# Top-6 routing on one Trainium2 core: a token table from one-hot products and gathered rows, in place of rows scattered into zeroed expert slots

**Profiler page.** How to read it: one execution, slowest core, us unless ns; L and a number is a source line. 1 busy time by engine, 2 the same in 40 slices (tenths; PEclk the granted TensorE clock), 3 DMA queues, 4 the chain that set the end, 5 groups by cost and what they waited for, 6 DMA issues and landing times. The chain is left out here.

```text
span 6092.7 us, 79079 instructions
## 1 busy us (share of the span) xinstructions
PE 5182.1 (85%) x25900; PEld 3051.3 (50%) x25900; DVE 4330.2 (71%) x8814; ACT 2803.0 (46%) x5994; POOL 3320.3 (54%) x1922
## 2 busy tenths in 40 slices
PE   6667777777656999999899899999989989996977
PEld 2222222222214666666555466666655555554755
DVE  5999999999996777777433377778753336662349
ACT  5666666666663555555211255555531113331233
POOL 5999989989984444444111244444421117775424
PEclk8888888888867999999999999999999999998988
DMA  5555545555541111111111111111111125444756
GB/s 131 128 119 128 139 116 131 129 126 129 126 105 52 41 44 45 44 41 47 56 52 54 54 34 34 34 33 35 33 54 52 52 93 161 137 127 113 209 179 193
DMA packets 502556, 550.10 MB, mean 90 GB/s; under 512 B 73121, under 2 KB 402805, under 8 KB 498052
## 3 DMA queue, kind: packets, MB, share of 16 engines
q1 hardware_dynamic: 465348, 523.66, 31.7%
q10 hardware_dynamic: 9152, 19.19, 0.9%
q0 software_dynamic: 27648, 2.19, 0.4%
HBM read 395.86 MB, written 218.35 MB: 101 GB/s over the span
## 5 line engine op out<-in xcount | busy, mean ns | idle before, releaser
L607 POOL TENSOR_TENSOR db<-durep,brep 128x2048 f32<-128x2048 f32 x256 | 1160.8, 4535 | 165.2 <-DVE p_h L514 155.5
L1096 POOL TENSOR_TENSOR rn<-n,mhalf 128x16 f32<-128x16 f32 x128 | 375.1, 2931 | 1080.1 <-DVE n L1054 1080.1
L466 ACT ACTIVATE p_h<-dlrep,am 128x512 f32<-128x512 f32 x1024 | 704.0, 691 | 209.9 <-DVE hh L525 178.5
L321 PE MATMUL p_acc<-hh,fold 128*32 128x512 f32 x2048 | 351.2, 765 | 512.8 <-DVE hh L525 512.0
L514 DVE TENSOR_TENSOR_SCAN p_h<-p_h,hlast,db 128x512 f32<-128x512 f32 x576 | 717.4, 1276 | 0.0
L938 ACT ACTIVATE probT<-p_t 128x512 f32<-128x512 f32 x256 | 152.9, 597 | 818.2 <-PE p_t L855 818.2
L525 DVE TENSOR_TENSOR hh<-p_h,crep 128x512 f32<-128x512 f32 x768 | 515.0, 671 | 0.0
L800 PE MATMUL p_qk<-wqkv,hT 128*128 128x512 f32 x1024 | 488.4, 600 | 2.5 <-DVE rot_sin L1048 1.6
L1855 POOL DMA_INDIRECT dispatched<-xe,idx x384 | 395.5, 1030 | 130.7 <-issue 113.0
L1390 POOL TENSOR_TENSOR grstd<-grstd,mhalf 128x4 f32<-128x4 f32 x32 | 32.6, 1019 | 789.9 <-DVE grstd L1317 789.9
L868 PE MATMUL p_o<-probT,v 128*64 128x128 f32 x4096 | 406.0, 279 | 12.5 <-DVE probT L1031 7.3
(11 more groups left out here) (257 smaller groups left out, 11813.4 us busy)
## 6 DMA issues: line engine op xcount, KB each, us to landing
dlrep<-delta_rows SPq DMA_DIRECT2D x256, 256.0 KB
durep<-drive_rows SPq DMA_DIRECT2D x256, 256.0 KB
ew<-in_L_ffn_w SPq DMA_DIRECT2D x192, 176.0 KB
brep<-bc_rows SPq DMA_DIRECT2D x64, 256.0 KB
crep<-bc_rows SPq DMA_DIRECT2D x64, 256.0 KB
delta_rows<-dl SPq DMA_DIRECT2D x64, 256.0 KB
drive_rows<-du SPq DMA_DIRECT2D x64, 256.0 KB
hx<-stream SPq DMA_DIRECT2D x256, 64.0 KB, 1.9
```

Of the source, the lines that this page charges most:

```text
L321: ins = pe.matmul(p_acc[32 * j:32 * j + 32, :], fold[:], hh[s % 2][:, j], start=False, stop=(g == NG - 1), skip_group_check=True)
L466: act.activation(p_h[:, (i % BANKS) * CH:(i % BANKS + 1) * CH], dlrep[use % 2][:, j], ACT.Exp, scale=am[:, q, j, g:g + 1]).then_inc(s_ex, 1)
L607: pool.tensor_tensor(out=db[s % 2][:], in0=durep[use % 2][:], in1=brep[c % 2][:, g:g + 1, :].to_broadcast([P, 4, CH]), op=ALU.mult).then_i ...
L1096: pool.tensor_tensor(out=rn[k][:], in0=n2[k][:], in1=mhalf[:], op=ALU.pow).then_inc(s_rn, 1)
```

**Timings so far.**

| what | us |
|---|---|
| median of 3 runs | 6097.39 |
| profiled execution, its own time | 6094.44 |
| span of the profile | 6092.7 |
| whole span: PE / DVE / ACT / POOL busy | 5182.1 / 4330.2 / 2803.0 / 3320.3 |
| routing, 5050 to 5560 us (510 us): PE / DVE / ACT / POOL busy | 448.01 / 322.01 / 149.66 / 398.29 |
| experts, 5590 to 5815 us (225 us): PE / DVE / ACT / POOL busy | 191.92 / 68.87 / 44.37 / 98.72 |
| granted TensorE clock, routing and experts | 0.97 and 0.98 |

**Reference program.**

```python
scores = jax.nn.softmax(xf @ gate_w.T, axis=-1)
_, idx = jax.lax.top_k(scores + gate_b, K)                 # K = 6 of E = 64
weights = jnp.take_along_axis(scores, idx, axis=1)
flat_e = idx.reshape(-1); order = jnp.argsort(flat_e); se = flat_e[order]
counts = jnp.bincount(flat_e, length=E); starts = jnp.cumsum(counts) - counts
pos = jnp.arange(T * K) - starts[se]; tok = order // K
xb = jnp.zeros((E, CAP, D)).at[se, pos].set(xf[tok], mode='drop')   # CAP = 128
h = silu(einsum('ecd,eid->eci', xb, w1)) * einsum('ecd,eid->eci', xb, w3)
yb = jnp.einsum('eci,edi->ecd', h, w2)
y = zeros.at[tok].add(yb[se, min(pos, CAP - 1)] * weight * (pos < CAP))
z = silu(xf @ ws1.T) * (xf @ ws3.T) @ ws2.T                # shared expert
return y + z
```

**Modification.** Routing stores each normalised row with its scores once, in token order. For each chunk VectorE makes two sets of one-hot vectors from the slot numbers (which expert, which place in it), ScalarE scales the expert's one-hots by the token's number in two parts, and TensorE multiplies and sums them over 24 products, so that a table of 64 experts by 128 places collects token numbers. One last product joins the two parts and turns the table; two index tables stay in SBUF. GpSimd has no indirect store in routing any more; in the experts stage it gathers each expert's 128 rows by the table, six experts ahead, and scatters the results as before. The turned rows have two buffers. The order of TensorE's and VectorE's steps within a chunk is changed. The zeroing of slots in the attention layer is gone.

```diff
 attention():
-            def clear_slots(n): ...
-                if l == 0 and now and t % (NT // NZ) == 0:
-                    clear_slots(t // (NT // NZ))
 route():
-    xT = sb("rxT", [P, DH, CH])
+    xT = [sb(f"rxT{k}", [P, DH, CH]) for k in range(2)]
 # SyncE
             def store_norm(f):
                 sp.wait_ge(s_ln, f + 1)
-                sp.dma_start(tiles(xn1_d[f * CH:(f + 1) * CH, :]),
-                             xe[f % NX3][:, :, 0:D]).then_inc(s_sxn[f % NX3], 16)
+                sp.wait_ge(s_sc, f + 1)
+                sp.dma_start(tiles(xe_d[f * CH:(f + 1) * CH, :]), xe[f % NX3][:]).then_inc(s_sxn[f % NX3], 16)
 # TensorE
+            def invert(c):
+                if c + 1 < NC:
+                    pe.wait_ge(s_lsub, c + 2)
+                else:
+                    pe.wait_ge(s_sl, c + 1)
+                pe.wait_ge(s_oht, c + 1)
+                pe.wait_ge(s_ohp, c + 1)
+                for i in range(CT * TOPK):
+                    ins = pe.matmul(p_inv, oh_t[:, i].rearrange("p a e -> p (a e)"), oh_p[:, i], start=(i == 0),
+                                    stop=(i == CT * TOPK - 1))
+                ins.then_inc(s_inv, 1)
                 shared(c, 0)
                 keys(c, 0)
+                if c > 0:
+                    invert(c - 1)
+                keys(c, 1)
                 shared(c, 1)
                 positions(c)
-                keys(c, 1)
+                keys(c, 2)
                 shared(c, 2)
-                keys(c, 2)
-                keys(c, 3)
                 if c + 1 < NC:
                     turn(c + 1)
+                keys(c, 3)
                 shared_out(c)
             key_sums(NC - 1)
+            invert(NC - 1)
+            pe.wait_ge(s_acc, NC)
+            pe.wait_ge(s_both, 1)
+            pe.matmul(p_l[:, 0:NE], inv[:], both[:], start=True, stop=True).then_inc(s_tab, 1)
 # ScalarE
+            def tokens(c):
+                if c == 0:
+                    act.wait_ge(s_part, 1)
+                else:
+                    act.wait_ge(s_inv, c)
+                act.wait_ge(s_ohe, c + 1)
+                for j in range(CT):
+                    of = slice(j * TOPK, (j + 1) * TOPK)
+                    act.activation(oh_t[:, of, 0], oh_e[:, of], ACT.Copy, scale=float(CT * c + j + 1))
+                act.activation(oh_t[:, :, 1], oh_e[:], ACT.Copy, scale=part[:]).then_inc(s_oht, 1)
+                if c + 1 < NC:
+                    turn(c + 1)
                 if c + 2 < NC:
                     front(c + 2)
-                if c + 1 < NC:
-                    turn(c + 1)
                 keys(c)
                 shared_out(c)
+                tokens(c)
 # VectorE
-                (token numbers into xe, slot numbers into idx, with a wait for the stores of chunk c - 2)
+            def one_hots(c):
+                def wide(t, n):
+                    return t[:, :, 0:TOPK].unsqueeze(3).to_broadcast([P, CT, TOPK, n])
+                dve.wait_ge(s_s8, c + 1)
+                dve.tensor_copy(slot[:], s8[:]).then_inc(s_slot, 1)
+                dve.wait_ge(s_slot, c + 1)
+                dve.tensor_single_scalar(place[:], slot[:], CAP - 1, op=ALU.bitwise_and).then_inc(s_place, 1)
+                dve.wait_ge(s_place, c + 1)
+                dve.tensor_tensor(out=base[:], in0=s8[:], in1=place[:], op=ALU.subtract).then_inc(s_first, 1)
                 if c > 0:
+                    dve.wait_ge(s_inv, c)
+                    dve.wait_ge(s_oht, c)
+                dve.tensor_tensor(out=oh_p[:].rearrange("p (j m) n -> p j m n", j=CT), in0=wide(place, P),
+                                  in1=places[:].unsqueeze(1).unsqueeze(1).to_broadcast([P, CT, TOPK, P]),
+                                  op=ALU.is_equal).then_inc(s_ohp, 1)
+                dve.wait_ge(s_first, c + 1)
+                dve.tensor_tensor(out=oh_e[:].rearrange("p (j m) n -> p j m n", j=CT), in0=wide(base, NE),
+                                  in1=eb[:].unsqueeze(1).unsqueeze(1).to_broadcast([P, CT, TOPK, NE]),
+                                  op=ALU.is_equal).then_inc(s_ohe, 1)
+            def collect(c):
...
+                dve.wait_ge(s_inv, c + 1)
+                dve.tensor_tensor(out=inv[:], in0=p_inv, in1=inv[:], op=ALU.add).then_inc(s_acc, 1)
                 keys(c, 0)
+                if c > 0:
+                    collect(c - 1)
+                keys(c, 1)
                 if c + 1 < NC:
                     normalise(c + 1)
                 shared(c, 1)
-                keys(c, 1)
                 positions(c)
+                keys(c, 2)
                 shared(c, 2)
-                keys(c, 2)
+                one_hots(c)
                 keys(c, 3)
                 if c + 2 < NC:
                     mix(c + 2)
                 rotate(c)
 # GpSimd
-            def dispatch(c, j):
-                for m in range(TOPK):
-                    pool.indirect_dma_start(
-                        out=xb_d, out_offset=bass.IndirectOffsetOnAxis(ap=idx[c % 2][:, j, m:m + 1], axis=0),
...
 experts():
-    EB, U, AHEAD = EI // 2, 8, 4
+    EB, U, AHEAD = EI // 2, 8, 6
-                sp.dma_start(xe[k][:], xb_d[e * CAP:(e + 1) * CAP, :]).then_inc(s_x[k], 16)
+            def gather(e):
+                if e >= U:
+                    pool.wait_ge(s_yb, e - U + 1)
+                pool.indirect_dma_start(out=xe[:, e % U], out_offset=None, in_=xe_d,
+                                        in_offset=bass.IndirectOffsetOnAxis(ap=take[:, e:e + 1], axis=0), bounds_check=T - 1,
+                                        oob_is_err=False).then_inc(s_x[e % U], 16)
+            pool.memset(xe[:], 0.0).then_inc(s_clear, 1)
+            pool.wait_ge(s_clear, 1)
+            for e in range(AHEAD):
+                gather(e)
             for e in range(NE):
                 k = e % U
-                pool.wait_ge(s_idx, e + 1)
+                if e + AHEAD < NE:
+                    gather(e + AHEAD)
                 pool.wait_ge(s_yb, e + 1)
                 if e > 1:
                     pool.wait_ge(s_add[(e - 2) % U], 16 * ((e - 2) // U + 1))
                 pool.indirect_dma_start(... scatter of yb, as before, indices now put[:, e:e + 1] ...)
```

More of the change, by code:

```diff
@@ L74, in program @@
     ssm_out = nc.dram_tensor("ssm_out", [CH + T, D], F32).ap()
-    xb_d = nc.dram_tensor("dispatched", [NE * CAP, EXT], F32).ap()
     x1_d = nc.dram_tensor("x1", [T, D], F32).ap()
-    xn1_d = nc.dram_tensor("xn1", [T, D], F32).ap()
+    xe_d = nc.dram_tensor("rows_and_scores", [T, ROW], F32).ap()
     xt_d = nc.dram_tensor("xn_turned", [NC * P, DH * CH], F32).ap()
@@ L96, in program @@
         zrow = const("zrow", [P, D])
+        take, put = const("take", [P, NE], I32), const("put", [P, NE], I32)
         with nc.cleanup_on_exit(), ExitStack() as ctx:
@@ L103, in program @@
             with nc.cleanup_on_exit(), ExitStack() as ctx:
-                attention(nc, ctx, A, rows, l, ident, identb, mhalf, xb_d)
+                attention(nc, ctx, A, rows, l, ident, identb, mhalf)
             with nc.cleanup_on_exit(), ExitStack() as ctx:
@@ L107, in program @@
         with nc.cleanup_on_exit(), ExitStack() as ctx:
-            route(nc, ctx, A, rows, x_in, ssm_out, xb_d, x1_d, xn1_d, xt_d, y_d, odd_d, kv_d, ident, mhalf, zrow)
+            route(nc, ctx, A, rows, x_in, ssm_out, x1_d, xe_d, xt_d, y_d, odd_d, kv_d, take, put, ident, mhalf, zrow)
         with nc.cleanup_on_exit(), ExitStack() as ctx:
-            experts(nc, ctx, A, xb_d, y_d, odd_d, ident)
+            experts(nc, ctx, A, xe_d, y_d, odd_d, take, put, ident)
         with nc.cleanup_on_exit(), ExitStack() as ctx:
-            final(nc, ctx, A, x1_d, xn1_d, xt_d, y_d, odd_d, kv_d, out_rows, ident, mhalf)
+            final(nc, ctx, A, x1_d, xe_d, xt_d, y_d, odd_d, kv_d, out_rows, ident, mhalf)
 def allocators(nc, ctx, tag=""):
@@ L731, with attention @@
 WLOADS = 19
-def attention(nc, ctx, A, rows, l, ident, identb, mhalf, xb_d):
+def attention(nc, ctx, A, rows, l, ident, identb, mhalf):
     sb, ps, sem = allocators(nc, ctx, f"_{l}")
@@ L758, in attention @@
         ("p_qk", 2 * INNER), ("p_v", INNER), ("p_s", 2 * INNER), ("p_t", 2 * INNER), ("p_o", INNER)))
[L759 to L763, removed]
+    s_w, s_none = (sem(n) for n in ("a_weights", "a_none"))
     s_hx, s_base, s_res, s_out = ([sem(f"a_{n}{k}") for k in range(2)] for n in ("hx", "base", "res", "out"))
@@ L985, in _ @@
                     values(f)
-            if l == 0:
-                act.wait_ge(s_zeroed, 16 * NZ)
         @block.vector
@@ L1077, in _ @@
         def _(pool):
-            if l == 0:
-                pool.memset(slot_zeros[:], 0.0).then_inc(s_zeros, 1)
             def scale_table(f):
@@ L1400, in _, with route @@
                                    op=ALU.add).then_inc(s_rb, 1)
-def route(nc, ctx, A, rows, x_in, ssm_out, xb_d, x1_d, xn1_d, xt_d, y_d, odd_d, kv_d, ident, mhalf, zrow):
```

(135 more changed lines are left out.)

**Effect.** Change in run time: +0.73%.

The changed kernel takes 6141.23 us (median of 8 runs, 6137.64 to 6143.92) against 6097.39 us: ratio 1.0073, 95% interval 1.0062 to 1.0084. The profiled execution spans 6138.9 us, 46.2 us more than before.

| mark | before | after | difference |
|---|---|---|---|
| first slot-position product of routing | 5035.2 | 5038.4 | +3.2 |
| last one | 5514.5 | 5594.4 | +79.9 |
| first transpose of the experts | 5580.92 | 5627.68 | +46.8 |
| last transpose of the experts | 5796.7 | 5842.2 | +45.5 |
| end of the span | 6092.7 | 6138.9 | +46.2 |

A forecast was written before the change was run, and what follows sets the result against it. Routing's pace was taken as TensorE's in-order program with VectorE close behind, the experts as bound by TensorE. Terms in us: 49 (routing) - 31 (hand-over) + 2 - 2 = +18, giving 6115 us, range 6072 to 6135.

The forecast's parts named there:

- The hand-over to the experts: Between routing and experts: TensorE's 48.79 us idle before the first expert's transpose shrinks to some 17 us, 31 us off.
- A new wait of about 4.4 us for kr: In each routing chunk: one-hots delay the rotated keys by 5.9 us, turning TensorE's 2.1 us slack into a 4.4 us stall.
- The chunk at 35.5 us: Routing chunk: 32.0 us, less 2.4 of old waits, plus 1.5 for inversion products and 4.4 of stall, gives 35.5 us.
- 49 us added by routing: Routing stage: about 14 chunks each 3.5 us longer add about 49 us; the last two chunks don't stall.
- The experts, allowed 0 to 8 us more: Experts stage: stays bound by TensorE; gathers joining GpSimd's queue fit with little room, allowed 0 to 8 us.
- Zeroing off the path, worth 0 to 3 us: Zeroing of the slots, now removed: it lay off the path, so dropping it was worth 0 to 3 us.
- The strongest way to the other side: Routing: one-hots fit VectorE's 11 us idle per chunk, chunk stays 32 us, kernel 6067 us; faster by over 0.2% given 0.24.

**Why the prediction was wrong.**

I forecast 6115 us, 6072 to 6135, with slower as the likeliest outcome. The kernel took 6141.2 us against 6097.4 before, slower as forecast but 6 us above the range. The step that failed is the length of a routing chunk: TensorE's clock was taken as unchanged by the new wait, a term put at nothing without a reason, and it cost 2.7 us per chunk.

The main cause of the 44 us is VectorE's work on the one-hots: two comparisons of 3.35 and 1.75 us per chunk in the path that paces it, with the wait of TensorE and the lower clock that follow from them. With the comparisons cut to two columns, and all of TensorE's and ScalarE's added work kept, the changed kernel took 6052.2 us in place of 6141.2. Added alone to the kernel before, they brought it from 6097 to 6175.4 us, but mostly in another way: they stretched one of GpSimd's scattered stores per chunk from 0.98 to over 5 us, and until GpSimd's delay reached the other engines a chunk had grown by 1.4 us only.

- **The hand-over to the experts, forecast 31 us shorter: held.** TensorE's wait for the first expert rows fell from 48.79 to 11.06 us, and from the last position product to the first expert transpose it is 33.1 us less. Some 17 us were allowed for the hand-over that remains, and it took 13.3. Two terms were off in opposite directions: the barrier took 1.7 us where 8 were put, and the clearing with the first gather 8.7 where 6 were put. The last inversion and the table took 2.9, as put.
- **A new wait of about 4.4 us for kr, the rotated keys, in place of 2.1 us of slack: held, 4.28 us, in part by luck.** The terms that the forecast names, 5.9 us more for VectorE, TensorE there 3 us earlier and 2.1 us of slack, make 6.8 us and not 4.4. What they leave out is that VectorE's new work, 5.5 us in the trace, lengthened its way from the shared expert's third gated product to kr by 3.3 us only (12.2 to 15.5): it filled waits of 1.4 us that stood there, and one operation on the keys of 0.7 us had moved ahead. The estimate of the comparisons from the 1.23 us of a 1024-column operation, 3.5 and 1.8 us, measured 3.35 and 1.75. The Trainium skill ("VectorE: DVE Perf Modes", the section on the TRN2 errata) gives (N+151)/0.96 ns for an fp32 add of N columns, which would be 3357 and 1757 ns as an estimate. The trace agrees within 0.4%, though these are comparisons with a bf16 result.
- **The chunk at 35.5 us: failed, it is 37.5 us.** The forecast added the new wait and the inversion's products to the old chunk and took off the old waits; the omitted term is the clock. Behind the 4.28 us wait the products with kr take 3.78 us in place of 1.95, and the shared expert's first gated product 4.48 in place of 3.60: 2.7 us per chunk. The granted clock is 0.50 (1.2 GHz) in the 3.6 us behind the wait and 1.00 again 5.5 us after its end; its mean from 5100 to 5500 us, in routing, is 0.91 where it was 1.00. The Trainium skill ("TensorE: Matmul & The Clock Gate", the section on HAM oscillation) says of an array that waits for DMA between bursts that it drops to half rate and starts the next burst cold. This trace agrees, with VectorE in the place of the DMA. The proof is the run in which 68 unread products filled the wait: the clock was 1.00, the products with kr took 2.05 us and the gated one 3.60, and the kernel took 6109.7 us, 31.5 us less, with more work done. That is 5 us from the 6115 that I forecast.
- **49 us added by routing: mis-sized, 76.7 us.** The 31.5 us that came back with the full clock cover the 27.7 us that the forecast missed. In the steady chunk, 31.9 us before and 37.5 after, the pacing path grew by 3.3 us in VectorE's part, 1.7 in TensorE's part (the inversion and one more key product, less a wait of 1.1 us that went away) and 2.7 for the clock, less the 2.1 us of slack that it used up: 5.6 us in all.
- **The experts, allowed 0 to 8 us more: no cost.** From the first to the last transpose they took 215.8 us before and 214.5 after. GpSimd went from 98.7 to 164.3 us busy there and still kept ahead of TensorE.
- **Zeroing off the path, worth 0 to 3 us: no gain showed.** Routing's first position product comes 3.2 us later, not earlier. Over the traces of all variants it lies between 5031.7 and 5039.7 us, so 3.2 us are no sign of either.
- **The strongest way to the other side**, that the one-hots fit into VectorE's idle 11 us per chunk (10 by the trace): wrong. With the one-hots moved behind the rotation, kr was no longer late, and the kernel still took 6137.2 us: TensorE now waited 3.55 us for the second gated product. VectorE's idle time per chunk is made of short waits (2.6 us for ScalarE's part of a gated product, 1.8 for the exponentials), which don't add up to a place for 5 us in an in-order program.

Forecast and measured: +18 us against +44 (+46 in the profiled execution). The hand-over's forecast missed by 2 us, routing's by 28.

**What to carry to other kernels.**

Work taken off an engine with a queue of its own (here GpSimd, 313 us down to 19 in 400 us) gains what that queue held up at its end, here 33 us. Work put on a second engine whose path is nearly as long as the pace is paid for in every iteration: here 5.1 us of it cost 4.1 us per chunk at the full clock (34.7 us with the wait filled, 30.6 with the comparisons cut). Follow the path through both engines, from one product back to itself, before counting idle time as room. When a new wait of TensorE of about 4 us appears, look for the slow clock behind it: here 2.7 us on top of 4.3.

**What the runs showed of the hardware that was not expected.**

Waits of TensorE of 1.1 to 1.2 us twice per chunk left the granted clock at 1.00, waits of 3.6 to 4.3 us brought its mean to 0.91, and unread bf16 products in the wait kept it at full rate and paid for themselves. A scattered store holds GpSimd for 0.98 us in nearly every case, 1.28 us with its issue; issued while VectorE made the one-hots (two operations, 5.1 us together), it took 5.2 to 6.4 us in all 16 chunks. Such a row of stores also delays any small operation behind it, by up to 7.5 us for VectorE.
